# Group-norm centering moved from VectorE into TensorE's re-tiling matmuls, with small reorderings around the recurrence's end

**Profiler page.** How to read it: one execution, slowest core, us unless ns; L and a number is a source line. 1 busy time by engine, 2 the same in 40 slices (tenths; PEclk the granted TensorE clock), 3 DMA queues, 4 the chain that set the end, 5 groups by cost and what they waited for, 6 DMA issues and landing times.

```text
span 1922.0 us, 37707 instructions
## 1 busy us (share of the span) xinstructions
PE 1846.4 (96%) x14320; PEld 1501.0 (78%) x14320; DVE 1112.3 (58%) x2100; ACT 1045.5 (54%) x1949; POOL 999.4 (52%) x1140
## 2 busy tenths in 40 slices
PE   7999999989996999999999999999999999999999
PEld 5777789534454788888888888888888888977798
DVE  4666656389989555444444445444444546756574
ACT  4566543434344655666656656556566564346542
POOL 6777741376654544654544545445445444348530
PEclk9999999999998999999999999999999999999999
DMA  6000010000001222322332233223223310000001
GB/s 242 2 2 2 2 58 1 1 1 1 1 1 45 71 83 82 106 83 83 95 94 87 83 92 102 83 83 108 85 84 87 99 58 23 23 36 11 2 12 34
DMA packets 61841, 108.01 MB, mean 56 GB/s; under 512 B 7008, under 2 KB 42336, under 8 KB 60256
## 3 DMA queue, kind: packets, MB, share of 16 engines
q1 hardware_dynamic: 60784, 103.38, 17.3%
q10 hardware_dynamic: 880, 2.22, 0.3%
HBM read 103.47 MB, written 2.10 MB: 55 GB/s over the span
## 4 chain that ended last, share of the span: by engine, by line
PE 85%; DVE 6%; issue 4%; POOL 3%; ACT 2%; DMA 0%; DVEq 0%; SPq 0%; ACTq 0%; POOLq 0%
PE banks L864 18%; PE banks L935 9%; PE banks L892 9%; PE banks L629 7%; PE banks L646 7%; PE banks L471 7%; PE banks L924 6%; PE banks L905 3%; PE banks L480 3%; PE banks L553 2%; PE banks L528 2%; PE banks L539 2%; PE banks L510 2%; PE banks L465 2%; PE banks L913 1%
## 5 line engine op out<-in xcount | busy, mean ns | idle before, releaser
L2017 POOL TENSOR_TENSOR w_lo<-w2ring,w_hi 128x512 fp32r<-128x512 f32 x128 | 180.2, 1408 | 245.0 <-ACT w_hi L1147 245.0
L1840 DVE TENSOR_REDUCE nmax<-banks 128x4 f32<-128x260 f32 x128 | 54.2, 424 | 308.8 <-PE banks L905 308.8
L2100 POOL TENSOR_TENSOR wo_lo<-wo_ring,wo_hi 128x256 fp32r<-128x256 f32 x128 | 93.7, 741 | 238.6 <-ACT wo_hi L1355 238.5
L1828 DVE TENSOR_TENSOR v<-banks,dbv 128x512 f32<-128x512 f32 x128 | 88.6, 692 | 157.4 <-PE banks L892 157.3
L1355 ACT ACTIVATE wo_hi<-wo_ring 128x256 fp32r<-128x256 f32 x128 | 53.0, 417 | 186.4 <-PE banks L935 185.5
L935 PE MATMUL banks<-wo_hi,c_hi 128*128 128x256 f32 x512 | 147.3, 288 | 0.0
L935 PE MATMUL banks<-wo_lo,c_hi 128*128 128x256 f32 x512 | 144.9, 283 | 0.0
L935 PE MATMUL banks<-wo_hi,c_lo 128*128 128x256 f32 x512 | 144.7, 283 | 0.0
L1342 ACT ACTIVATE k<-banks,cols 128x512 f32<-128x512 f32 x128 | 88.2, 689 | 80.5 <-PE banks L864 80.5
L924 PE MATMUL banks<-PT,v 128*128 128x128 f32 x1024 | 124.7, 275 | 1.0 <-issue 0.8
L924 PEld LDWEIGHTS banks<-PT,v 128*128 128x128 f32 x1024 | 119.8, 192 | 1.7 <-issue 1.2
(11 more groups left out here) (236 smaller groups left out, 5421.7 us busy)
## 6 DMA issues: line engine op xcount, KB each, us to landing
w2ring<-in_w SPq DMA_DIRECT2D x128, 384.0 KB, 3.2
b2ring<-in_b SPq DMA_DIRECT2D x128, 128.0 KB, 3.9
wo_ring<-in_wo SPq DMA_DIRECT2D x128, 128.0 KB, 3.3
mlp_w<-in_mlp SPq DMA_DIRECT2D x6, 1024.0 KB, 7.5
wl<-in_wres SPq DMA_DIRECT2D x1, 2688.0 KB, 9.0
X<-in_x_in SPq DMA_DIRECT2D x4, 512.0 KB, 11.4
wb<-in_wres SPq DMA_DIRECT2D x2, 1024.0 KB, 11.4
ctxT<-in_ctx_in SPq DMA_DIRECT2D x4, 512.0 KB, 19.3
```

The lines of the kernel that those rows point to most:

```text
L1828: V.tensor_tensor(v2[i], held(("v2", v, i)).rearrange("p (s d) -> p s d", s=HV), dbv, ALU.add).then_inc(S["l2_v"], 1)
L2017: G.tensor_tensor(w2_lo[:, n % 2, :], w2ring[:, n % HR, 0:2 * KT * P], w2_hi[:, n % 2, :].bitcast(f32), ALU.subtract).then_inc(S["l2_wlo"], 1)
L2100: G.tensor_tensor(wo_lo[:, n % 2, :], wo_ring[:, n % WR, :], wo_hi[:, n % 2, :].bitcast(f32), ALU.subtract).then_inc(S["l2_wolo"], 1)
```

**Old kernel.**

| what | value |
|---|---|
| median of 3 runs | 1921.86 us (1919.81 to 1924.34) |
| the profiled execution: its time, its span | 1923.86 us, 1922.0 us |
| busy, share of the span: PE, DVE, ACT, POOL | 96%, 58%, 54%, 52% |
| chain that ended last: PE, DVE, issue, POOL, ACT | 85%, 6%, 4%, 3%, 2% |
| mean granted clock of TensorE | 0.987 of full speed |

**Reference program.**

```python
# layer 1
def step(s, rkvw):
    r_t, k_t, v_t, w_t = rkvw
    a = k_t[..., :, None] * v_t[..., None, :]
    out = jnp.einsum('bhi,bhij->bhj', r_t, u * a + s)
    s = a + w_t[..., :, None] * s
    return (s, out)
...
og = out.reshape(b, l, h, s_)                 # s_ = 8
m = og.mean(-1, keepdims=True)
va = ((og - m) ** 2).mean(-1, keepdims=True)
og = ((og - m) / jnp.sqrt(va + 1e-05)).reshape(b, l, e) * gn_w + gn_b
x1 = x + og * g @ Wo.T
xc = _ln(x1, ln2_w, ln2_b)                    # then the channel mixing
xk2 = xc + sx2 * ffn_maa_k
xr2 = xc + sx2 * ffn_maa_r
rr = jax.nn.sigmoid(xr2 @ Wfr.T)
kk = jnp.square(jax.nn.relu(xk2 @ Wfk.T))
return x1 + rr * (kk @ Wfv.T)
# layer 2, first attention, split into high and low parts by the kernel
qh = (q_in @ wq + bq).reshape(b, q_len, H, K)
kh = (kv_in @ wk + bk).reshape(b, t, H, K)
```

**Change tried.**

- The identity matmuls that bring the outputs back to tokens get other right-hand sides, loaded from a new input: a 128x128 centering matrix for the bonus term (same shape as the identity), and two 128x256 matrices for the state's term in place of a 128x128 identity that wrote a strided half. What arrives in PSUM has its group mean already taken off.
- VectorE's group sum and its subtraction are gone. ScalarE copies the bank to `gn` in their place.
- The two halves of this work are separate pieces: TensorE's at steps 3 and 5, ScalarE's copies at steps 4 and 6.
- In the last chunk, the channel mixing's output projection of the first chunk moves from step 5 to 7 on TensorE, and its update of X from step 7 to 8 on VectorE.
- After the last step, ScalarE and GpSimd split layer 2's first two query and key weights ahead of the value weights (GpSimd also ahead of the third chunk's shift), and GpSimd adds a bias to X only after the next two heads' weights.

```diff
@@ TensorE
-                def tokens_first(c):
+                def tokens_first(c, h):
+                    if c + h == 0:
+                        pe.wait_ge(s_center, 16)
                     pe.wait_ge(S["l1_oS"], 2 * (c + 1))
                     pe.wait_ge(S["l1_uv"], KT * (c + 1))
-                    for h in range(2):
-                        b = take(pe, ("og", c, h), "l1_cent", 2 * c + h + 1, MIDDLE)
-                        for i in range(2):
...
-                                mm(out[:, k * P:(k + 1) * P], rku[c % 2][:, k, tok], ident, start=(i + k == 0), stop=False,
-                                   skip_group_check=True)
-                            for q in range(2):
-                                last = mm(out.rearrange("p (x q j) -> p q j x", q=2, j=4)[:, q], oS[:, q, tok], ident,
-                                          start=False, stop=(i + q == 2), skip_group_check=True)
+                    b = take(pe, ("og", c, h), "l1_cent", 2 * c + h + 1, MIDDLE)
+                    for i in range(2):
...
+                            mm(out[:, k * P:(k + 1) * P], rku[c % 2][:, k, tok], center_f, start=(i + k == 0), stop=False,
+                               skip_group_check=True)
+                        for q in range(2):
+                            last = mm(out, oS[:, q, tok], center_s[:, q], start=False, stop=(i + q == 2), skip_group_check=True)
+                    last.then_inc(S["l1_og"], 1)
@@ after, on TensorE
-                    if j == 3:
-                        tokens_first(c)
+                    if j in (3, 5):
+                        tokens_first(c, j // 2 - 1)
@@ rwkv, on TensorE
-                            if j in (5, 13):
+                            if j in (7, 13):
                                 mixing_out(j // 8)
...
                     after(CHUNKS - 1, 3)
+                    after(CHUNKS - 1, 5)
@@ after, on ScalarE
+                    if j in (4, 6):
+                        h = j // 2 - 2
+                        act.wait_ge(S["l1_og"], 2 * c + h + 1)
+                        if c:
+                            act.wait_ge(S["l1_gn_tp"], KT * c)
+                        A(gn[:, h, :], held(("og", c, h)), ACT.Copy).then_inc(S["l1_cent"], 1)
@@ end of rwkv, on ScalarE
                     after(last, 2)
+                    after(last, 4)
+                    after(last, 5)
                     normed(EARLY)
-                    after(last, 5)
+                    after(last, 6)
+                    weights_hi(0)
                     fronts(EARLY)
-                    act.wait_ge(S["l1_og"], 2 * CHUNKS)
+                    after(last, 7)
+                    weights_hi(1)
                     for n in range(2):
-                        weights_hi(n)
                         value_weights_hi(n)
-                    after(last, 7)
                     after(last, 9)
@@ group_norm, on VectorE
-                    if piece == 0:
-                        dve.wait_ge(S["l1_og"], 2 * c + h + 1)
-                        if c:
-                            dve.wait_ge(S["l1_gn_tp"], KT * c)
-                        og = held(("og", c, h)).rearrange("p (g j) -> p g j", j=S8)
-                        settle(V.tensor_reduce(gn_sum[:, h, :], og, AX, ALU.add))
-                        V.scalar_tensor_tensor(xg, gn_sum[:, h, :].unsqueeze(2).to_broadcast([P, 64, S8]), -1.0 / S8,
-                                               og, ALU.mult, ALU.add).then_inc(S["l1_cent"], 1)
@@ rwkv, on VectorE
-                            if j in (7, 14):
-                                update(CHUNKS * FFN + j // 8)
+                            if j in (8, 14):
+                                update(CHUNKS * FFN + j // 12)
@@ end of rwkv, on GpSimd
                     context_parts_lo(0)
+                    weights_lo(0)
+                    weights_lo(1)
                     mixing_shift(2)
                     for n in range(2):
-                        weights_lo(n)
                         value_weights_lo(n)
-                    bias(CHUNKS * L2A)
@@ start of cross2, on GpSimd
                     for n in range(2):
                         weights_lo(n + 2)
                         value_weights_lo(n + 2)
+                    bias(CHUNKS * L2A)
@@ the new input
+def centering():
+    p, f = np.arange(P), np.arange(D)
+    parts = [np.eye(P) - (p[:, None] // S8 == p[None, :] // S8) / S8]
+    for q in range(2):
+        same = p[:, None] % 32 == f[None, :] // S8
+        parts.append(same * ((4 * q + p[:, None] // 32 == f[None, :] % S8) - 1.0 / S8))
+    return np.concatenate(parts, axis=1).astype(np.float32)
```

More of the change, by code:

```diff
@@ L136, with build @@
 NWRES = _at
-def build(nc, t_x, t_ctx, t_state, t_ltor, t_cross, t_bmask, t_cols, t_rows, t_consts, t_wres, t_mlp,
+def build(nc, t_x, t_ctx, t_state, t_ltor, t_cross, t_bmask, t_cols, t_rows, t_consts, t_center, t_wres, t_mlp,
           t_w2, t_b2, t_wo2, t_out):
@@ L167, in build @@
         rows = view(keep("rows", len(ROWS) * D), "p (r d) -> p r d", d=D)
+        center = at("center", held_to[0] - len(ROWS) * D, P + 2 * D)
+        center_f, center_s = center[:, 0:P], view(center[:, P:], "p (q n) -> p q n", q=2)
         consts_at = held_to[0]
@@ L192, in build @@
         small = keep("small", 16)
-        gn_sum = view(keep("gn_sum", 2 * 64), "p (s g) -> p s g", s=2)
         R = -(-held_to[0] // 8) * 8
@@ L345, in build @@
             sem, ("vectors_in", "w_qkv_in", "w_self_in", "w_cross_in", "w_l1_in", "w_l3_in", "preset", "masks_in", "rows_in", "state_in"))
-        s_ident, s_rows0, s_sel = sem("ident_in"), sem("first_rows_in"), sem("select_in")
+        s_ident, s_rows0, s_sel, s_center = sem("ident_in"), sem("first_rows_in"), sem("select_in"), sem("center_in")
         s_x = [sem(f"x_in{c}") for c in range(CHUNKS)]
@@ L686, in total @@
                     last.then_inc(S["l1_rs_used"], 1)
-                def tokens_first(c):
+                def tokens_first(c, h):
+                    if c + h == 0:
+                        pe.wait_ge(s_center, 16)
                     pe.wait_ge(S["l1_oS"], 2 * (c + 1))
                     pe.wait_ge(S["l1_uv"], KT * (c + 1))
-                    for h in range(2):
-                        b = take(pe, ("og", c, h), "l1_cent", 2 * c + h + 1, MIDDLE)
-                        for i in range(2):
-                            tok = slice((2 * h + i) * P, (2 * h + i + 1) * P)
-                            out = b[:, i * D:(i + 1) * D]
-                            for k in range(KT):
-                                mm(out[:, k * P:(k + 1) * P], rku[c % 2][:, k, tok], ident, start=(i + k == 0), stop=False,
-                                   skip_group_check=True)
-                            for q in range(2):
-                                last = mm(out.rearrange("p (x q j) -> p q j x", q=2, j=4)[:, q], oS[:, q, tok], ident,
-                                          start=False, stop=(i + q == 2), skip_group_check=True)
-                        last.then_inc(S["l1_og"], 1)
+                    b = take(pe, ("og", c, h), "l1_cent", 2 * c + h + 1, MIDDLE)
+                    for i in range(2):
+                        tok = slice((2 * h + i) * P, (2 * h + i + 1) * P)
+                        out = b[:, i * D:(i + 1) * D]
+                        for k in range(KT):
+                            mm(out[:, k * P:(k + 1) * P], rku[c % 2][:, k, tok], center_f, start=(i + k == 0), stop=False,
[3 more added lines that the diff above has]
+                    last.then_inc(S["l1_og"], 1)
                 def mix(c, i):
@@ L1223, in after @@
                     if j in (5, 7):
-                        h = (j - 5) // 2
+                        h = j // 2 - 2
                         act.wait_ge(S["l1_cent"], 2 * c + h + 1)
@@ L1716, in group_norm @@
                             settle(V.scalar_tensor_tensor(r, sd, 1.5, r, ALU.add, ALU.mult))
+                        dve.wait_ge(S["l1_cent"], 2 * c + h + 1)
                         V.tensor_tensor(xg, xg, root[:, h, :].unsqueeze(2).to_broadcast([P, 64, S8]), ALU.mult).then_inc(S["l1_gn"], 1)
                 def after(c, j):
-                    if j in (4, 5, 6, 8, 10, 11):
-                        group_norm(c, *{4: (0, 0), 5: (1, 0), 6: (0, 1), 8: (1, 1), 10: (0, 2), 11: (1, 2)}[j])
+                    if j in (6, 8, 10, 11):
+                        group_norm(c, *{6: (0, 1), 8: (1, 1), 10: (0, 2), 11: (1, 2)}[j])
                     if j == 13:
@@ L1812, in rwkv @@
                     split(CHUNKS * L2A)
-                    after(last, 4)
-                    after(last, 5)
                     after(last, 6)
@@ L2225, in _ @@
                 load_weights(sp, s_wl1, wl1, "L1_m1", "L1_W")
+                sp.dma_start(center, t_center).then_inc(s_center, 16)
                 sp.wait_ge(S["l1_rs_used"], CHUNKS * QUADS)
@@ L2349 @@
         "bmask": g("mask_BxS2_bf1").view(np.uint8).reshape(CHUNKS, NT, 2, SEQ).transpose(2, 0, 1, 3).reshape(2, CHUNKS * NT * SEQ),
```

(2 more changed lines are left out.)

**Estimate beforehand.** VectorE was taken to set the recurrence's pace, with TensorE nearly as full. From 1921.9 us, 5 us for the recurrence (8.3 less 3.5) and 1 us after the last step gave 1915.9 us; range 1909 to 1921 us.

**Effect.** About level: a run takes 0.16% less time than it did.

The changed kernel takes 1919.49 us (median of 20 runs, 1916.44 to 1921.87) where the kernel before takes 1923.39 us (median of 20). The medians are 3.9 us apart, the means 3.2 us (1919.66 against 1922.84); the ratio by which the runs are compared from here on is 0.9984, 95% interval 0.9976 to 0.9991. That is about 3.1 us less (1.7 to 4.6), where 6 us were forecast.

The account below looks back on a forecast made before the run.

Parts of the forecast that it names:

- the recurrence's part: Recurrence, three chunks: 8.3 us off VectorE less 3.5 us for TensorE's wider matmuls, about 5 us gained.
- 2.8 us a chunk off VectorE: Recurrence: group sum and subtraction, 0.69 us each per half, leave VectorE; 8.3 us in the three chunks that count.
- the width's price: Recurrence, TensorE: matmuls on the state's output grow from 128 to 256 columns, costing 1.2 us a chunk, 3.5 us in three.
- way to the other side: Recurrence and tail: later spread of v loses 1.5 us a chunk, late normalisation 1.5 us; about 1927 us; slower 0.08.
- The tail: After the last step: earlier weight splits and later bias, against ScalarE's copy and square delaying the normalisation; 1 us gained.
- the risk in the second row: After the last step: ScalarE copies and squares the first half, about 1.2 us, ahead of the third mixing chunk's normalisation.

**Why the prediction was right in direction, and by which errors the recurrence's part came near.**

The main cause. The changed kernel is 3.1 us faster (1.7 to 4.6) because work in the recurrence was spread over steps: TensorE's lump of group-norm matmuls was cut in two, and the channel mixing's projection in the last chunk moved out of the way of the second half. With the projection back at its old step the kernel took 1.0010 of the time before, and with the halves joined again 1.0007. Against that stand about 6 us for the wider centering matmuls: at 128 columns the kernel took 0.9952.

Words used below: a step's length is the time from the start of its VectorE scan to the start of the next; scans are numbered from 0 in each chunk; "chunk 1 to 3" are the three chunks beside which the group norm of the chunk before is done; the tail runs from the last sum of the recurrence to layer 2's first value matmul.

**What the centering itself was worth: nothing in the recurrence.** It was the headline of the change, and the forecast had it gain 5 us there. The kernel before with the halves alone took 55.44, 56.11 and 63.85 us in chunks 1 to 3. The changed kernel with only the channel mixing back at its old steps, which has the halves and the centering on TensorE, took 55.42, 55.58 and 64.92 us. In the steps that hold this work:

| us, over the steps of the group norm's matmuls | chunk 1 | chunk 2 | chunk 3 (to scan 9, with the projection) |
|---|---|---|---|
| before | 11.10 | 11.09 | 21.21 |
| before, with halves only | 10.09 | 10.09 | 21.21 |
| halves and centering, mixing at its old steps | 10.06 | 10.08 | 22.88 |
| changed (mixing moved too) | 10.06 | 10.06 | 19.14 |

(From scan 4 to scan 7 in chunks 1 and 2, to scan 9 in chunk 3.) The halves gave 1.0 us in each of chunks 1 and 2, the centering gave 0.0 there and cost 1.7 us in chunk 3, and the moved projection gave 3.7 us in chunk 3. Halves and moved projection on the kernel before, with the centering left on VectorE, was not run; if the rows add up, its recurrence would be 5.7 us shorter, an estimate, against 4.1 us for the change by the same rows.

**"VectorE sets the pace of the recurrence, so the 2.8 us a chunk that it is relieved of are gained": true of one step, not of the changed recurrence.** In the kernel before, TensorE's and VectorE's lumps stood one behind the other. Its timeline at steps 3 to 6 of chunk 1 (start, duration, engine, work, idle before):

```profile
445.68 0.68 PE L698 MATMUL banks<-consts,rku 128*128 128x128 f32 x4 [0.21 <-DVE rku L1677]
...
448.88 0.61 PE L701 MATMUL banks<-consts,oS 128*128 128x128 f32 x4
449.24 0.48 PE L673 MATMUL banks<-v_hi,sel_r 128*128 128x512 f32 x1
...
450.21 0.70 DVE L1687 TENSOR_TENSOR banks<-banks,k1T 128x512 f32<-128x512 f32 x1 [0.91 <-ACT banks L1161]
450.94 1.22 DVE L1691 TENSOR_TENSOR_SCAN stS<-wdec,banks 128x512 f32<-128x512 f32 x1
...
452.08 0.67 DVE L1703 TENSOR_REDUCE gn_sum<-banks 128x64 f32<-128x512 f32 x1
...
452.78 0.69 DVE L1704 SCALAR_TENSOR_TENSOR gn<-gn_sum,banks 128x512 f32<-128x512 f32 x1
...
453.39 1.40 DVE L1666 SCALAR_TENSOR_TENSOR xm<-banks,cols,sxT 128x512 f32<-128x512 f32 x2
...
454.70 0.69 DVE L1687 TENSOR_TENSOR banks<-banks,k1T 128x512 f32<-128x512 f32 x1
...
456.70 0.50 PE L673 MATMUL banks<-v_hi,sel_r 128*128 128x512 f32 x1 [0.62 <-DVE stS L1691]
```

The 32 matmul records from 445.68 to 449.24 us hold back the spread of v (L673), so VectorE stands 0.91 us. Then VectorE's own extra work stands between two scans (450.94 and 455.43), and TensorE stands 0.62 us. In the changed kernel:

```profile
444.33 1.03 PE L704 MATMUL banks<-center,oS 128*128 128x256 f32 x4
...
445.01 0.58 PE L675 MATMUL banks<-v_hi,sel_r 128*128 128x512 f32 x1
...
446.08 0.70 DVE L1698 TENSOR_TENSOR banks<-banks,k1T 128x512 f32<-128x512 f32 x1 [1.27 <-ACT banks L1164]
446.81 1.22 DVE L1702 TENSOR_TENSOR_SCAN stS<-wdec,banks 128x512 f32<-128x512 f32 x1
...
449.31 0.71 PE L701 MATMUL banks<-center,rku 128*128 128x128 f32 x4
...
451.17 1.03 PE L704 MATMUL banks<-center,oS 128*128 128x256 f32 x4
...
451.85 0.58 PE L675 MATMUL banks<-v_hi,sel_r 128*128 128x512 f32 x1
...
452.92 0.70 DVE L1698 TENSOR_TENSOR banks<-banks,k1T 128x512 f32<-128x512 f32 x1 [1.15 <-ACT banks L1164]
```

TensorE's lines carry no idle time, and it is VectorE that stands, 1.27 and 1.15 us. In the kernel before with the halves alone it is the other way round: VectorE has the sums and subtractions still, and it goes from scan to scan without idle time:

```profile
445.41 0.67 DVE L1703 TENSOR_REDUCE gn_sum<-banks 128x64 f32<-128x512 f32 x1
446.11 0.69 DVE L1704 SCALAR_TENSOR_TENSOR gn<-gn_sum,banks 128x512 f32<-128x512 f32 x1
446.71 0.69 DVE L1687 TENSOR_TENSOR banks<-banks,k1T 128x512 f32<-128x512 f32 x1
447.44 1.22 DVE L1691 TENSOR_TENSOR_SCAN stS<-wdec,banks 128x512 f32<-128x512 f32 x1
```

From scan to scan, by the runs' traces, in us:

| chunk 1 | scan 4 to 5 | 5 to 6 | 6 to 7 | sum |
|---|---|---|---|---|
| before | 4.17 | 4.49 | 2.44 | 11.10 |
| changed | 3.22 | 3.17 | 3.67 | 10.06 |
| changed, both halves at step 3 | 5.86 | 3.16 | 2.44 | 11.46 |
| before, with halves only | 3.17 | 3.16 | 3.76 | 10.09 |
| changed, two sums for each half on VectorE | 3.29 | 4.61 | 2.43 | 10.33 |
| changed, centering at 128 columns | 2.39 | 3.17 | 2.84 | 8.40 |

From the first row to the third: VectorE's relief takes 1.33 us off one step, the width puts 1.69 us on another. From the third to the second: the halves take 1.40 us off. And once there are halves and wide matmuls, the relief is worth 0.27 us a chunk when plain VectorE work of the same length (2.8 us) is put back: its step grows to 4.61 us while TensorE does the second half, and the next step falls from 3.67 to 2.43 us. The halves in the kernel before reach 10.09 us with VectorE's work still there. At 128 columns the same relief is worth 1.69 us, from 10.09 to 8.40 us, and the width takes 1.66 us of it away again: the lump that VectorE no longer had stood on TensorE instead. So the term "2.8 us a chunk off VectorE" was at most 1.7 us in a middle chunk and nothing in chunk 3 (21.21 us with the halves alone, and 22.88 us with the centering too, which is the width's price in full). A busy share of 95% over a stretch did not say which engine ended each step. The forecast's way to the other side, that TensorE feeds the spread of v later in each step and every chunk loses 1.5 us, is what the single lump did: 11.46 us against 11.10 us before, a loss of 0.4 us. The halves, which the forecast left out, hid it.

The Trainium skill (Perfetto Trace Analysis, Optimization Strategy) says that where the most-contended engine changes over time, interleaving the regimes may help. Read for single steps, the traces agree: 11.46 us for the lump against 10.06 us for the same matmuls in two pieces.

**The width's price: mis-sized.** The prediction took 1.2 us a chunk from the busy time of as many matmuls of that size elsewhere, 3.5 us in all. By the run at 128 columns it is 1.66, 1.66 and 1.73 us in the three chunks, 5.05 us, and 2.1 us more in the tail, which the sum had left out; 7.2 us by the traces, about 6 us timed. The direct reading is in the timeline: four records of the state's output took 0.61 us and now take 1.03 us, 0.105 us each, 16 records a chunk, 1.68 us. The group from which the price was borrowed stands in runs of 16 records, 3.62 us each, and the centering in runs of 4, 1.03 us each: 4 x 3.62 = 14.5 us and 16 x 1.03 = 16.5 us for the same 64 records. The mean of one record, 379 ns there and 275 ns for 128 columns, would have given 64 x 0.104 = 6.7 us, 1.7 us a chunk.

The Trainium skill (FP8 and Floating Point Precision, TensorE Precision Notes) states that true FP32 takes 4 passes through the array. At the 2.4 GHz that the granted clock of 1.00 means here, 128 more columns would be an estimated 4 x 128 / 2.4 GHz = 0.213 us a matmul. The trace agrees: a matmul is two records there, 0.21 us more.

**The moved channel mixing: missing from the sum, and the largest gain.** The last chunk was 3.6 us longer with the projection at its old step (64.92 against 61.35 us). What the move is worth without the halves was not run; with both halves joined at step 3 and the projection moved, chunk 3 took 62.01 us, 0.7 us more than with the halves. The changed kernel with only the projection and its update put back, in that chunk:

```profile
564.84 0.71 PE L701 MATMUL banks<-center,rku 128*128 128x128 f32 x4
...
566.70 1.03 PE L704 MATMUL banks<-center,oS 128*128 128x256 f32 x4
567.56 3.62 PE L482 MATMUL banks<-wl,kkT 128*128 128x256 f32 x16
570.83 0.59 PE L675 MATMUL banks<-v_hi,sel_r 128*128 128x512 f32 x1
...
571.92 0.70 DVE L1698 TENSOR_TENSOR banks<-banks,k1T 128x512 f32<-128x512 f32 x1 [5.19 <-ACT banks L1164]
```

The second half and the 3.62 us projection fall in the same step, the spread of v comes behind both, and VectorE stands 5.19 us. In the changed kernel the projection comes two steps on, and the wait is 1.73 us:

```profile
566.74 1.03 PE L704 MATMUL banks<-center,oS 128*128 128x256 f32 x4
567.41 0.59 PE L675 MATMUL banks<-v_hi,sel_r 128*128 128x512 f32 x1
...
568.49 0.70 DVE L1698 TENSOR_TENSOR banks<-banks,k1T 128x512 f32<-128x512 f32 x1 [1.73 <-ACT banks L1164]
...
569.42 3.62 PE L482 MATMUL banks<-wl,kkT 128*128 128x256 f32 x16
```

**The recurrence's sum: 5 us forecast, 4.5 us measured, and that is luck.** Two errors met: the relief counted too high and the width too low on one side, the halves and the moved mixing not counted on the other. The 5 us were to come from the centering, and none of the 4.5 us did. The whole kernel gained 3.1 us of the 6 us forecast, as the tail went the other way.

**The tail: the wrong sign.** 1 us of gain was forecast; it became 2.6 us longer (35.23 to 37.81 us). The new order alone on the kernel before changed nothing (1.0000, 0.9986 to 1.0014; tail 35.42 us). Where the time went can be read from the starts of TensorE's work, in us:

| from start to start | before | changed | changed, centering at 128 columns |
|---|---|---|---|
| last sum to the first group-norm matmul | 1.78 | 1.78 | 1.78 |
| to the transposes of the third mixing chunk | 4.49 | 6.29 | 5.46 |
| to the first split matmul | 5.78 | 2.25 | 2.25 |
| to the last of the first 12 pairs of split matmuls | 7.92 | 6.72 | 5.23 |
| to the first of the second 12 | 2.44 | 5.50 | 7.01 |
| to the last of them | 5.13 | 7.57 | 6.25 |
| to the first value matmul | 7.69 | 7.70 | 7.69 |
| tail | 35.23 | 37.81 | 35.67 |

The forecast had named the risk in the second row and counted 1 us of gain all the same: ScalarE copies and squares the first half ahead of the normalisation, which TensorE's transposes wait for (in its way to the other side this cost 1.5 us). The normalisation in the kernel before, in the changed kernel and in the changed kernel at 128 columns:

```profile
618.54 2.08 ACT L1013 ACTIVATE xn<-X,nmr,rstd 128x256 f32<-128x256 f32 x4 [2.32 <-POOL nmr L1913]
...
612.71 2.06 ACT L1016 ACTIVATE xn<-X,nmr,rstd 128x256 f32<-128x256 f32 x4
...
608.14 2.06 ACT L1016 ACTIVATE xn<-X,nmr,rstd 128x256 f32<-128x256 f32 x4
```

It starts 4.05, 5.87 and 5.03 us behind the last sum: 1.0 us later for the copy and the square, 0.8 us more for the width, for which the copy waits. With the splits and the bias in their old order this was the whole loss (tail 37.04 us, 1.8 us longer). With the new order the first split matmul came earlier, but TensorE stood again ahead of the first scores:

```profile
626.34 0.69 PE L908 MATMUL banks<-k,q 128*64 128x65 f32 x16 [1.84 <-ACT q L1347]
...
628.32 1.13 PE L908 MATMUL banks<-k,q 128*64 128x65 f32 x16 [1.29 <-ACT q L1347]
```

Of the 3.5 us won ahead of the first split matmul, 3.1 us went there. ScalarE makes q for these scores behind a step of the group norm, which waits for VectorE's second sum of squares; that sum stands in VectorE's list behind the mixing's products, and these wait for GpSimd's shift, which now stands behind the low weights. In the changed kernel:

```profile
621.09 3.02 DVE L1750 SCALAR_TENSOR_TENSOR xm<-sxT,cols,hT 128x512 f32<-128x512 f32 x3 [2.33 <-POOL sxT L2009]
624.03 0.67 DVE L1711 TENSOR_REDUCE gn_var<-gnsq 128x64 f32<-128x512 f32 x1
...
624.74 0.40 ACT L1240 ACTIVATE gn_sd<-gn_var,eps 128x128 f32<-128x128 f32 x1 [4.68 <-DVE gn_var L1711]
```

That ScalarE step starts 16.0 us behind the last sum in the kernel before and 16.2 us with the new order alone, 17.9 us in the changed kernel and 17.8 us with the order of the splits and the bias put back: the order of the splits does not move it, the late normalisation does. The changed kernel's stretches show (us, PE, PEld, DVE, ACT, POOL, clock, DMA):

```profile
617.16:620.90 3.74, 3.74 (x10) 2.92 (x11) 1.52 (x3) 2.87 (x5) 2.68 (x3) 0.56 0.09 30
...
624.50:629.40 4.90, 1.77 (x33) 1.51 (x33) 1.06 (x3) 4.65 (x10) 4.69 (x8) 0.84 0.65 197
629.40:634.60 5.20, 5.20 (x14) 4.12 (x13) 4.46 (x9) 2.41 (x4) 4.22 (x5) 0.50 0.52 171
634.60:640.00 5.40, 5.40 (x20) 3.41 (x19) 3.86 (x6) 3.70 (x6) 2.40 (x2) 0.99 0.00 0
```

For 5.2 us the granted clock is 0.50, 1.2 GHz, after a stretch in which TensorE was busy 1.8 of 4.9 us, and it had been 0.56 over the first 3.7 us of the split matmuls too. The kernel before has one such stretch, 5.5 us at 0.50, right after its one long wait of 4.7 us. So the first 12 pairs of split matmuls took 1.2 us less and the second 12 took 2.4 us more, for the same work (5.13 us for 12 pairs at 2.4 GHz). Seen from the second 12: they start 22.41 us behind the last sum in the kernel before and 22.54 us in the changed one, as the scores stand ahead of them, and then they take 5.13 and 7.57 us. The early start of the first 12 won nothing there, and the second slow stretch is nearly the whole of the 2.6 us. The first slow stretch cost nothing: with both halves joined at step 3, which leaves the tail's program as it is, the first 12 ran at the full clock in 5.20 us, the second 12 started 22.57 us behind the last sum, and the tail took 37.40 us. With the new order alone on the kernel before, the second 12 started at 20.82 us and took 6.91 us.

**What to carry to other kernels.**

In a pipeline of engines that each run a list in order, ask step by step which engine ends the step; a busy share over the whole stretch does not tell what a saving is worth. Cutting one engine's lump in two and placing each half where no other lump stands gave more here than moving 2.8 us a chunk of work to another engine, but the halves alone (0.9997) gave too little to be told from nothing, and with the centering added while the second half stood beside another lump the gain was gone (1.0010): the placement has to be right in every chunk. Before an operation is folded into a matmul to spare a cheap one, price the added columns at what one more record of that width takes, not at the busy time of a group that stands in longer runs; here they cost about 6 us, twice what the whole change gained. And take a change with several parts apart before crediting its headline: here two smaller parts of it made the gain.

**What the runs showed that was not expected.**

- 2.8 us of plain work a chunk on an engine that is already busy 55 of 60 us cost 0.27 us (0.9984 with and without it), since the neighbour engine's next lump ran beside it. Taking the real work off that same engine was worth 1.7 us a chunk while the neighbour's matmuls stayed at 128 columns.
- 128 added columns cost 0.105 us a record in the centering group (9.8 to 16.5 us of busy time over 64), while another fp32 group of 256 columns shows 14.5 us over 64, with the same mean of one record (380 and 379 ns): matmul records overlap in time, and the second group stands in runs of 16 (3.62 us) where the first stands in runs of 4 (1.03 us).
- The first split matmul came 3.5 us earlier after the last sum with the new order alone (8.6 against 12.1 us), and the stretch it opens took 35.42 us against 35.23: all of it was given back within some 20 us.
